# Key products of neighbouring chunks: narrow column tiles with the sides exchanged, then two transposes

## What was changed

Per head, `before` loads the 64 rows of `ke` as weights and streams the 32 columns of `kk`. `after` loads the 32 columns of `kk` as weights and streams the 64 of `ke`, so each product fills a column tile of 32, one per group of heads, and the result is turned. All sixteen products are now made in leaf 4. ScalarE copies them, negated, to a new tile `gx`; in leaf 5 TensorE turns `gx` by two 128x128 transposes into the same bank, and ScalarE copies that to `gc`, whose layout is now by head pair within a group and then by group. The queue that loads chunk c+2 waits for the products (`gx_mm`), not for the turned ones.

```diff
-    gc = sb("gc", [P, H // 2, CHUNK])
+    gc, gx = sb("gc", [P, 2, GROUPS * CHUNK]), sb("gx", [P, HG, 2 * CHUNK])
...
-                sp.wait_ge(sig["gc_mm"], c + 1)
+                sp.wait_ge(sig["gx_mm"], c + 1)
...
-        def chunk_products(n, heads):
+        def chunk_products(n):
 
             pe.wait_ge(sig["chunk_in"][n % 2], 64 * (n // 2) + 128)
             if n - 1 > 0:
                 pe.wait_ge(sig["scaled_far"], n - 1)
-            for h in heads:
-                q, j = divmod(h, HG)
-                mm = nc.tensor.matmul(ps[64 * (h % 2):64 * (h % 2) + 64, B7, CHUNK * (h // 2):CHUNK * (h // 2) + CHUNK],
-                                      ke[(n - 1) % 2][:, q, :, :, j].rearrange("p l r -> p (l r)"), kk[n % 2][:, q, :, j],
-                                      start=True, stop=True)
-                if h == H - 1:
-                    mm.then_inc(sig["gc_mm"], 1)
+            for j in range(HG):
+                for q in range(GROUPS):
+                    mm = nc.tensor.matmul(ps[32 * q:32 * q + 32, B7, 2 * CHUNK * j:2 * CHUNK * (j + 1)], kk[n % 2][:, q, :, j],
+                                          ke[(n - 1) % 2][:, q, :, :, j].rearrange("p l r -> p (l r)"), start=True, stop=True)
+            mm.then_inc(sig["gx_mm"], 1)
+
+        def products_turned(n):
+
+            pe.wait_ge(sig["gx_ev"], n)
+            for i in two:
+                mm = nc.tensor.transpose(ps[:, B7, P * i:P * i + P], gx[:, 2 * i:2 * i + 2, :].rearrange("p j x -> p (j x)"), ident[:, :])
+            mm.then_inc(sig["gc_mm"], 1)
...
-                    mm = acc(ps[32 * i:32 * i + 32, BASE[q], P * q:P * q + P], gc[rws, h // 2, :], ur[rws, h // 2, :])
+                    mm = acc(ps[32 * i:32 * i + 32, BASE[q], P * q:P * q + P], gc[rws, i // 2, CHUNK * q:CHUNK * q + CHUNK], ur[rws, h // 2, :])
...
-            if not last and l in (4, 5):
-                heads = range(H // 2 * (l - 4), H // 2 * (l - 3))
-                chunk_products(n, heads)
+            if not last and l == 4:
+                chunk_products(n)
+            if not last and l == 5:
+                products_turned(n)
...
-                if l == 5 and not last:
+                if l == 4 and not last:
                     if c == 0:
                         stored(act)
+                    act.wait_ge(sig["gx_mm"], c + 1)
+                    nc.scalar.activation(gx[:, :, :].rearrange("p j x -> p (j x)"), ps[:, B7, 0:2 * P], ACT.Copy, scale=-1.0).then_inc(sig["gx_ev"], 1)
+                if l == 5 and not last:
                     act.wait_ge(sig["gc_mm"], c + 1)
-                    nc.scalar.activation(gc[:, :, :].rearrange("p h t -> p (h t)"), ps[:, B7, 0:H // 2 * CHUNK], ACT.Copy, scale=-1.0).then_inc(sig["gc_ev"], 1)
+                    copy(gc[:, :, :].rearrange("p i x -> p (i x)"), ps[:, B7, 0:2 * P]).then_inc(sig["gc_ev"], 1)
```

More of the change, by code:

```diff
@@ L509, in recur @@
     HALVES = (range(0, 2), range(2, 4))
-    sig = signals(sem, "p2_", "decay_in consts cleared pk1 pk2 first u ci ct_mm ct_ev gb_mm gm ru wn wold zd z0 scaled_near found_near scaled_far found_far gc_mm gc_ev ut_mm ut_a ut_v t2_mm ur_a ur_v bs_mm bs_a bs_v bt_mm up_mm st sa dpq pqadd pqd bsq_mm bsq_ev btq_mm pb_ev pb psum out xt_in ones abs sums_mm thr tern piece_out wg_in gate_mm gate gate_out", "chunk_in piece_in")
+    sig = signals(sem, "p2_", "decay_in consts cleared pk1 pk2 first u ci ct_mm ct_ev gb_mm gm ru wn wold zd z0 scaled_near found_near scaled_far found_far gx_mm gx_ev gc_mm gc_ev ut_mm ut_a ut_v t2_mm ur_a ur_v bs_mm bs_a bs_v bt_mm up_mm st sa dpq pqadd pqd bsq_mm bsq_ev btq_mm pb_ev pb psum out xt_in ones abs sums_mm thr tern piece_out wg_in gate_mm gate gate_out", "chunk_in piece_in")
     AHEAD, FIRST = LEAVES - 1, 1
```

## The program it belongs to

```python
def step(St, inp):
    kt, qt, vt, at, bt = inp
    Sk = jnp.einsum('bhij,bhj->bhi', St, kt)
    err = Sk - vt
    Sn = at[..., None] * St - (bt[..., None] * err)[..., None] * kt[:, :, None, :]
    ot = jnp.einsum('bhij,bhj->bhi', Sn, qt)
    return (Sn, ot)
tfirst = lambda u: u.transpose(1, 0, 2, 3)
S0 = jnp.zeros((Bb, H, DV, DQK), x.dtype)
_, outs = jax.lax.scan(step, S0, (tfirst(k), tfirst(q), tfirst(v), tfirst(a), beta.transpose(1, 0, 2)))
```

## Baseline

| | us |
|---|---|
| median of 3 executions | 759.86 (757.54 to 774.85) |
| profiled execution, its own time | 758.8 |
| its span, slowest core (all cores 752.9 to 756.6) | 756.6 |
| TensorE matmul busy | 644.7 (85%) |
| TensorE weight load busy | 469.0 (62%) |
| VectorE busy | 530.1 (70%) |
| GpSimd busy | 382.6 (51%) |
| ScalarE busy | 323.1 (43%) |
| TensorE's share of the chain that ended last | 57% |
| of that, line 698 (the key products) | 4% |
| ScalarE idle ahead of `gc`, until line 698 | 24.9 (14 times) |

### Profiler output for the unedited kernel

The page is one execution under the profiler, slowest core; times in us unless marked ns, Lnnn a source line. Parts: engine busy times, 40 slices in busy tenths (PEclk is TensorE's granted clock), DMA queues, the critical chain, the costliest instruction groups (busy, mean ns, idle before and its releaser), DMA issues.

```text
span 756.6 us, 16313 instructions; the slowest of 8 cores (752.9 to 756.6 us)
## 1 busy us (share of the span) xinstructions
PE 644.7 (85%) x6032; PEld 469.0 (62%) x6032; DVE 530.1 (70%) x1331; ACT 323.1 (43%) x976; POOL 382.6 (51%) x458
## 2 busy tenths in 40 slices
PE   4958768575869999999999999998999999999973
PEld 1423334234557787787787777786767676767662
DVE  4797979887637557667567577677586968656295
ACT  1765656473535554444444344443334333321100
POOL 7052343434464575776666676775556565641000
PEclk8987988897989999999999999999999999998996
DMA  8269897638853633632724513422404030090000
GB/s 251 64 165 306 184 264 203 186 95 213 253 149 111 194 92 107 182 112 85 224 94 104 194 41 117 154 78 79 139 2 141 2 140 2 2 292 16 1 0 7
DMA packets 57314, 95.48 MB, mean 126 GB/s; under 512 B 3570, under 2 KB 38259, under 8 KB 54804
## 3 DMA queue, kind: packets, MB, share of 16 engines
q1 hardware_dynamic: 55220, 90.78, 39.6%
q10 hardware_dynamic: 2016, 3.67, 3.3%
HBM read 65.83 MB, written 27.82 MB: 124 GB/s over the span
## 4 chain that ended last, share of the span: by engine, by line
PE 57%; DVE 9%; ACT 3%; issue 2%; POOL 0%; DVEq 0%; ACTq 0%
PE ps L674 20%; PE ps L669 5%; PE ps L659 5%; PE ps L698 4%; PE ps L711 4%; PE ps L680 3%; PE ps L717 2%; PE ps L732 2%; PE ps L685 2%; DVE p_top L1537 2%; DVE p_zw L1543 2%; PE ps L857 1%; ACT p_cols L893 1%; PE ps L1387 1%; PE ps L810 1%
## 5 line engine op out<-in xcount | busy, mean ns | idle before, releaser
L1160 POOL TENSOR_TENSOR p_wd<-p_wd,p_rows 128x128 f32<-128x128 f32 (+2 forms) x95 | 107.9, 1136 | 76.9 <-DVE p_wd L997 76.9
L893 ACT ACTIVATE p_rows<-ps 128x256 f32<-128x256 f32 x128 | 51.0, 399 | 180.8 <-PE ps L659 180.8
L674 PE MATMUL ps<-p_wd,p_gp 128*128 128x128 f32 x672 | 112.6, 289 | 5.2 <-POOL p_wd L1160 5.2
L194 PE MATMUL ps<-p_xT,p_w 128*128 128x512 f32 (+1 forms) x256 | 105.9, 572 | 4.7 <-DMA p_w<-wpack 4.7
L997 DVE TENSOR_TENSOR p_gp<-ps,keep_mn 128x256 f32<-128x256 f32 x224 | 101.8, 490 | 7.0 <-PE ps L669 7.0
L674 PEld LDWEIGHTS ps<-p_wd,p_gp 128*128 128x128 f32 x672 | 89.8, 193 | 19.7 <-issue 9.9
L194 PEld LDWEIGHTS ps<-p_xT,p_w 128*128 128x128 f32 x256 | 51.8, 213 | 62.3 <-issue 51.3
L271 DVE SCALAR_TENSOR_TENSOR p_y<-ps,p_cw,p_y 128x511 f32<-128x511 f32 (+2 forms) x144 | 79.4, 605 | 9.2 <-ACT p_y L217 8.8
L1160 POOL TENSOR_TENSOR p_state<-p_state,p_decay 128x512 f32<-128x512 f32 x60 | 76.5, 1276 | 8.7 <-DMA p_decay<-scratch_ac 8.7
L997 DVE TENSOR_TENSOR p_u<-ps,p_ru 128x128 f32<-128x128 f32 x128 | 37.1, 290 | 58.9 <-PE ps L674 57.8
L1160 POOL TENSOR_TENSOR p_ru<-p_rows 128x128 f32<-128x128 f32 x128 | 60.7, 475 | 20.2 <-ACT p_kt L893 19.8
(11 more groups left out here) (188 smaller groups left out, 1322.5 us busy)
## 6 DMA issues: line engine op xcount, KB each, us to landing
p_decay<-scratch_ac SPq DMA_DIRECT2D x15, 1024.0 KB, 7.3
p_w<-wpack SPq DMA_DIRECT2D x16, 512.0 KB, 11.8
p_ia<-scratch_ia SPq DMA_DIRECT2D x14, 512.0 KB, 3.8
p_ke<-scratch_ke SPq DMA_DIRECT2D x14, 512.0 KB, 4.6
scratch_ia<-p_ia SPq DMA_DIRECT2D x3, 2048.0 KB, 12.5
scratch_ke<-p_ke SPq DMA_DIRECT2D x3, 2048.0 KB, 16.1
p_strength<-scratch_beta ACTq DMA_DIRECT2D x14, 256.0 KB, 6.4
p_kk<-scratch_kk SPq DMA_DIRECT2D x14, 256.0 KB, 4.9
```

The source lines that it names most:

```text
L194: mm = nc.tensor.matmul(ps[:, u % BANKS, 0:n], w[hg % 2][:, what, k, hh, :], xT[:, k, lo:S], start=(k == 0), stop=(k == KT - 1))
L674: return nc.tensor.matmul(out, lhsT, rhs, start=False, stop=True, skip_group_check=True)
L893: copy = lambda o, i: nc.scalar.activation(o, i, ACT.Copy)
L1160: mul = lambda o, a, b: nc.gpsimd.tensor_tensor(o, a, b, ALU.mult)
```

## Expected

TensorE was taken to bound the chunks (57% of the chain of waits). Per chunk 2.17 - 1.1 - 0.22 = 0.85 us, 12.8 over 15 chunks, less 2: about 11 us off 759.9, predicting 749 us (744.5 to 757).

## On the chip

Run time went down by 0.61%.

The change made the kernel faster by 0.6%: 756.22 us in the median against 760.65, ratio 0.9939 with a 95% interval of 0.9918 to 0.9961. The medians count every execution, while the ratio leaves out the few in which half of the chip ran at a lower clock. That is about 4.6 us; 11 were forecast, and 756.22 lies inside the stated range, near its slow end. The profiled execution took 756.14 us with a span of 754.3.

What follows compares the result with a forecast made beforehand.

Steps and rivals of the forecast that it cites:

- The products and the transposes: TensorE, each chunk: sixteen products 1.0 to 1.2 us instead of 2.17, two added transposes 0.22 us; net gain 0.85 us.
- the 12.8 that the prediction counted: TensorE, all 15 chunks: gain of 12.8 us at 0.85 us per chunk, before 2 us is taken off.
- ScalarE's extra copy: Between two leaves, about 0.38 us, over 2 us ahead of the transposes needing it, ScalarE 43% busy; should not show.
- I take off 2 us: Lost gain: GpSimd's product of six blocks follows its wait by only 0.23 us; TensorE waits for others in first chunks.
- The rival of the prediction: Strided moving side stops tile overlap: products stay 136 ns, transposes add, 0.3 us per chunk, about 764 us; no separate chance.

## Review

### Why the prediction was wrong

**The products and the transposes: right in kind, a little too small.** The prediction took 1.1 us for sixteen products over four column tiles instead of 2.17, and 0.22 us for the two transposes, 0.85 us net in a chunk. The chain shows 1.11 and 0.22 us, and 0.2 us more were saved because the product behind a transpose cost 0.22 us and not the 0.42 it cost behind the old products. So TensorE came 1.05 us sooner through every chunk, in 15 chunks 15.8 us. That is 3 us more than the 12.8 that the prediction counted, and it hid a part of the loss below. ScalarE's extra copy cost nothing, as forecast: the transposes that need it waited 0.0 us.

**The step that failed: "I take off 2 us" for what GpSimd and the first chunks would eat.** It was right that GpSimd's unbroken work stood close behind the path: ahead of its product of six blocks in leaf 6 it had a pause of only 0.23 us to give up. But 2 us was no sum from rows, and it counted GpSimd and the first chunks only. The price was paid by VectorE, whose instructions on SBUF operands had to wait for GpSimd's, and it was four to six times as large, 8.0 us on core 4 and 12.4 on core 1:

- In chunks 3 and 8 to 10, 0.85 us of the 1.05 was lost in each, 3.4 us in all. VectorE's second comparison of the ternary weights, SBUF to SBUF, started 0.64 us into GpSimd's product of six blocks and ended 0.28 us after it, 1.45 us long (before the change it came later, took 0.60 us and ended 0.28 us after that product too); the last leaf's first product stood behind it. With the comparison cut to one column in chunks 8 to 10, they fell from 27.4 to 26.6 us.
- In chunk 13, on every core, VectorE's product of u and rows in the last leaf took 4.46 us instead of 0.73 to 0.81. It was held off until GpSimd's series of eight instructions, from the state's decay on, had ended. TensorE stood for 3.38 us and then ran 3.4 us at half its clock. The chunk grew from 37.7 to 41.3 us where 36.7 was due, a loss of 4.6 us.
- On one core of the profiled execution, core 1, the same befell chunk 14 as well (41.1 instead of 36.7 us), and the slowest of eight cores is the time. From the first chunk's start to the last one's, seven cores became 6 to 9 us faster and core 1 only 2. In the other executions of the changed kernel too the slowest core is some 4 to 10 us behind the middle one (2 us in the profiled execution before the change); that this is again a second long product is likely and not shown, as they left no trace.

On core 4 the sum closes to within half a us: 15.8 - 3.4 - 4.6 = 7.8 us, and 1.1 us more from chunk 0 than its share make 8.9; its stretch from the first chunk's start to the last one's shrank by 8.5 us, from 469.5 (188.9 to 658.4) to 461.0 (186.0 to 647.0). The rest of the 13.1 us by which its span fell lies ahead of the chunks and behind them, where the kernel is unchanged and cores of one run differ by some us. On core 1 a further 4.4 are lost.

**Main cause of the outcome.** TensorE's path became 1.05 us shorter per chunk; over half of that was given back because VectorE's instructions on SBUF now fell so that GpSimd held them off. What shows it: with one wait added to the changed kernel, which made GpSimd pause until VectorE's product was done, all long products and the clock drop vanished and chunk 13 took 36.7 or 36.8 us on every core instead of 41.2 to 41.4. The changed kernel then took 0.9874 (0.9823 to 0.9924) of the kernel before, against 0.9939 (0.9918 to 0.9961) without that wait; the same wait in the kernel before gave 0.9994 (0.9959 to 1.0028). That ratio stands for about 9.7 us (6 to 14), so most of the 11 us that were forecast is there once the long products are gone.

The Trainium skill, "SBUF — State Buffer", section "Who interferes with whom", says that a VectorE instruction with two SBUF inputs contends with a GpSimd one that reads SBUF, as does a tensor_scalar in a two-port mode, and that the later one is blocked for the whole of the other. The trace agrees in kind: the products from PSUM beside them keep to 0.28 or 0.29 us. In length it shows more: 4.46 us is not the rest of one instruction (0.61 us) but of eight in a row, and there the measurement decides.

**The rival of the prediction,** that the strided side would keep the four tiles from overlapping, didn't come: busy time fell from 34.7 to 17.6 us.

**What stays open.** Each trace holds 24 products of u and rows in the last leaf of chunks 12 to 14, three on each of eight cores. As a rule VectorE gets its turn at the next seam between two GpSimd instructions. When it missed the first, it missed every seam until GpSimd paused. What makes it miss the first isn't settled. All misses seen have VectorE arriving inside GpSimd's decay of the state with the next instruction following at once. TensorE's changed work isn't needed: one of 24 missed in the kernel before once GpSimd's pauses there were filled with spare products. A long run of GpSimd isn't needed either: 2 of 24 missed after a run of three instructions. The distance from VectorE's arrival to the end of the decay matters, and very finely. In the changed kernel (9 misses) and in the same with the comparison cut (13 misses), all 12 products at 0.611 to 0.618 us missed and all 6 at 0.669 to 0.685, none of 17 at 0.691 to 0.701 and none of 4 at 0.769 to 0.777, but 4 of 5 at 0.820 to 0.823. That chunk 13 arrived at 0.611 to 0.618 us on every core fits its missing on every core. In the kernel before with GpSimd's work shifted, none of 48 missed at 0.53 to 0.63 us, but none of them arrived between 0.609 and 0.620. Yet the distance isn't all: at 1.020 to 1.023 us 2 of 5 missed, in one run. A run that moves the arrival in steps of 0.01 us would be needed.

### What to carry to other kernels

When the bounding engine is given less to do, VectorE's and GpSimd's work moves against each other; before counting the gain, list VectorE's SBUF-to-SBUF instructions on the path and the unbroken series of GpSimd that they may now meet. The price of a meeting is up to the whole series, here 3.7 us and the clock behind it. A wait that makes GpSimd pause for 0.2 us just where VectorE's product comes buys it off; with a pause of 0.33 us two instructions earlier, 2 of 24 products were still held off. With several cores, read the span of each: an accident that can befall any core sets the slowest.

### What was not expected of the hardware

- An instruction of VectorE was held off over seven seams between GpSimd's instructions (4.46 us, and up to 4.86), while elsewhere one seam sufficed (0.73 us); cores of one run differed in it at places that agree within 0.01 us (arrivals 1.020 to 1.023 us ahead of the decay's end, 2 of 5 held off).
- VectorE's product that is let in between two GpSimd instructions costs GpSimd little: the decay behind it took 1.34 us instead of 1.27.
- After the 3.38 us without work for TensorE the granted clock was half for 3.4 us, so that the eight transpositions of `ut` at line 737 took 1.88 us instead of the 1.06 of the kernel before.
